# A fused attention, state-space and quantised feed-forward kernel on one core: four weight loads, one centring, the start of the scan loop and part of its schedule are put elsewhere

**Profiler page.** The page is one execution under the profiler, slowest core; times in us unless marked ns, Lnnn a source line. Parts: engine busy times, 40 slices in busy tenths (PEclk is TensorE's granted clock), DMA queues, the critical chain, the costliest instruction groups (busy, mean ns, idle before and its releaser), DMA issues.

```text
span 539.8 us, 5082 instructions
## 1 busy us (share of the span) xinstructions
PE 397.8 (74%) x1484; PEld 222.7 (41%) x1484; DVE 399.8 (74%) x481; ACT 338.3 (63%) x601; POOL 367.3 (68%) x288
## 2 busy tenths in 40 slices
PE   5929999686896585899677599875656686665753
PEld 1303677353553242565343356542323352332523
DVE  3024255622589899989999988989999989879544
ACT  1102544413967876777779857996886786796253
POOL 3002563002878988979998998998789999969401
PEclk9968999968798887999678889998987887778865
DMA  8390000005600003710000470000056100000000
GB/s 314 83 205 10 1 2 0 2 0 185 286 0 5 1 1 128 279 60 4 0 1 17 159 273 21 4 22 0 0 177 231 60 2 22 1 1 0 0 23 22
DMA packets 11547, 35.10 MB, mean 65 GB/s; under 512 B 2320, under 2 KB 6208, under 8 KB 11296
## 3 DMA queue, kind: packets, MB, share of 16 engines
q1 hardware_dynamic: 11120, 33.99, 18.7%
q10 hardware_dynamic: 400, 0.79, 0.4%
HBM read 33.40 MB, written 1.38 MB: 64 GB/s over the span
## 4 chain that ended last, share of the span: by engine, by line
POOL 31%; DVE 11%; PE 9%; issue 9%; ACT 6%; DVEq 0%; ACTq 0%; POOLq 0%
POOL big L465 15%; POOL big L471 10%; DVE PS L1305 5%; PE PS L817 4%; PE PS L593 3%; POOL big L509 2%; ACT PS L1001 2%; DVE big L1314 1%; PE PS L743 1%; DVE big L1320 1%; POOL big L447 1%; DVE big L1399 1%; ACT big L1053 1%; ACT big L1010 1%; PE PS L797 1%
## 5 line engine op out<-in xcount | busy, mean ns | idle before, releaser
L817 PE MATMUL PS<-big,eighth 128*128 128x384 f32 x384 | 170.9, 583 | 74.3 <-POOL big L471 73.2
L1305 DVE TENSOR_TENSOR_SCAN PS<-PS,big 128x768 f32<-128x768 f32 x96 | 168.6, 1756 | 18.5 <-ACT PS L1001 16.2
L465 POOL TENSOR_TENSOR big<-big,bc 128x768 f32<-128x768 f32 x96 | 175.1, 1839 | 0.0
L817 PEld LDWEIGHTS PS<-big,eighth 128*128 128x128 f32 x384 | 81.9, 224 | 144.8 <-POOL big L471 93.6
L471 POOL TENSOR_TENSOR big<-big,bc 128x768 f32<-128x768 f32 x60 | 109.5, 1824 | 37.3 <-DVE big L1314 37.1
L1001 ACT ACTIVATE PS<-big,Aneg 128x384 f32<-128x384 f32 x192 | 103.7, 572 | 39.6 <-DVE big L1320 25.4
L1010 ACT ACTIVATE big<-big,guard,Ahalf 128x380 f32<-128x380 f32 x192 | 122.5, 690 | 0.0
L1314 DVE SCALAR_TENSOR_TENSOR big<-big,PS 128x768 f32<-128x768 f32 x60 | 57.0, 951 | 5.8 <-ACT big L1010 0.5
L430 POOL TENSOR_TENSOR big<-bc,cst_sb 96x1536 f32<-96x1536 f32 x8 | 22.0, 2753 | 56.2 <-ACT bc L911 45.9
L593 PE MATMUL PS<-big,w_in_sb 96*128 96x384 f32 x96 | 42.9, 586 | 5.5 <-DVE big L1266 5.0
L593 PE MATMUL PS<-big 128*64 128x34 f32 (+3 forms) x400 | 43.8, 287 | 0.0
(11 more groups left out here) (152 smaller groups left out, 486.8 us busy)
## 6 DMA issues: line engine op xcount, KB each, us to landing
bc<-bc_rows SPq DMA_DIRECT2D x32, 768.0 KB, 4.4
bc<-in_x_cols_dram SPq DMA_DIRECT2D x3, 512.0 KB, 6.5
bc<-in_x_cols_dram SPq DMA_DIRECT2D x1, 1536.0 KB, 8.7
out_dram<-h SPq DMA_DIRECT2D x4, 288.0 KB, 2.3
big<-in_f_in_dram SPq DMA_DIRECT2D x1, 768.0 KB, 18.0
bc<-in_cw_dram ACTq DMA_DIRECT2D x1, 576.0 KB, 5.7
h<-in_bo_dram SPq DMA_DIRECT2D x3, 192.0 KB, 15.1
w_in_sb<-in_w_in_dram SPq DMA_DIRECT2D x1, 576.0 KB, 13.0
```

The source lines that it names most:

```text
L465: P.tensor_tensor(pair(vR[:, g % VRING]), part(du, q, m).unsqueeze(1).broadcast_to([128, PAIR, QT]), rows_of(g, 0), ALU.mult).then_inc(sem ...
L817: ins = pe.matmul(y_sum, eighth[:, :], vR[:, g % VRING, QT * e:QT * (e + 1)], start=False, stop=True, skip_group_check=True)
L1305: V.tensor_tensor_scan(h_, h_, vR[:, g % VRING], 0.0, ALU.mult, ALU.add).then_inc(sem("scan_done"), 1)
```

**Starting point.**

- median of 3 runs: 541.2 us (537.76 to 542.29)
- the profiled execution's own time: 541.64 us
- its span, first to last instruction: 539.8 us
- busy: DVE, PE, POOL, ACT: 399.8, 397.8, 367.3, 338.3 us
- mean granted clock of TensorE: 0.855 of full speed
- chain that ended last: POOL, DVE, PE, issue, ACT: 31%, 11%, 9%, 9%, 6%

**Task.**

```python
t = conv(x, conv_w, stride 16) + conv_b                  # 16 x 64 x 192
h = softmax(q k^T * scale) v @ wo.T + bo                 # 12 heads of 16
h = concatenate([h, txt], axis=1)                        # 16 x 96 x 192
# state-space part, on layernorm(h)
xi, res = split(xn @ W_in); u = silu(causal_conv(xi))    # 384 channels
delta = softplus(x_dbl[:, :48] @ W_dt + b_dt)
dA_cumsum = exp(cumsum of later deltas * A)
xs = cumsum(delta * u * B * dA_cumsum) / (dA_cumsum + 1e-12)
h += ((xs * C).sum(n) + u * D) * silu(res) @ W_out       # 16 states n
# feed-forward part, on layernorm(h): two bit-linears
# each: rmsnorm * g, activations rounded to 127 levels of their largest, weights to -1, 0, 1
h += bitlinear(silu(gate) * up, w_out, g_out)
```

**Patch.**

1. SyncE issues the two feed-forward weights right behind `wo`, ahead of the nine loads of `bo` and text.
2. `FIRST_MIXER` starts at step 0; steps -6 to -1 are gone, and the stages of quarter 1 lie in steps 0 to 21.
3. `MIXER`: the third convolution tile and all that follows it up to `times_u` come three steps later, and the z stages one or two.
4. `center` of quarters 0 to 2 goes from GpSimd to ScalarE as three activations that give mean minus x; `scale_in` has -127 in place of 127.
5. ScalarE gets three tiny activations that load a function table: Softplus ahead of `x_out(0)`, Exp behind the softplus of quarter 0, Silu in step 103.
6. In quarter 3 VectorE makes the product with C in places 1, 4, 7 of a block of eight, not 1, 4, 6.
7. Each store is split into one of two tiles and one of one tile.

```diff
-VECTOR_C = (1, 4, 6)
+VECTOR_C = ((1, 4, 6), (1, 4, 6), (1, 4, 6), (1, 4, 7))
-             cv0=-26, cv1=-25, cv2=-24, tu0=-25, tu1=-24, tu2=-23, us0=-24, us1=-23, us2=-22, x=-21, x_out=-20,
-             dt0=-19, dt1=-19, dt2=-19, sp=-18, times_u=-16, later0=-14, later1=-11, later2=-9, edges=-6,
+             cv0=-26, cv1=-25, cv2=-21, tu0=-25, tu1=-24, tu2=-20, us0=-24, us1=-23, us2=-19, x=-18, x_out=-17,
+             dt0=-16, dt1=-16, dt2=-16, sp=-15, times_u=-13, later0=-14, later1=-12, later2=-9, edges=-6,
-FIRST_MIXER = dict(stats=-6, root=-6, xn=-5, turn=-5, turned=-4, xi0=-3, xi1=-2, xi2=-2, tap0=0, tap1=0, tap2=1,
+FIRST_MIXER = dict(stats=0, root=1, xn=2, turn=2, turned=3, xi0=3, xi1=4, xi2=4, tap0=4, tap1=5, tap2=5,
-FIRST_STEP, LAST_STEP = -6, STEPS + 33
+FIRST_STEP, LAST_STEP = 0, STEPS + 33
@@ SyncE's loads
             load("wo", wo_sb, wo)
+            load("ffn", f_in_raw, f_in.rearrange("p m n -> p (m n)"))
+            load("ffn", f_out_raw, f_out.rearrange("p m n -> p (m n)"))
...
-            load("ffn", f_in_raw, f_in.rearrange("p m n -> p (m n)"))
-            load("ffn", f_out_raw, f_out.rearrange("p m n -> p (m n)"))
@@ GpSimd
-            def center(q):
-                if q:
-                    job_here(pool, "q1", q - 1, 1)
-                P.tensor_tensor(xq, tiles(q), dmv[:, q, :, 0:1].broadcast_to([128, NTL, D]),
-                                ALU.subtract).then_inc(sem("centered"), 1)
-                P.tensor_scalar(S[:, 6], S[:, 6], 127.0, 0.0, ALU.mult, ALU.add).then_inc(sem("q1_scale"), 1)
+                P.tensor_scalar(S[:, 6], S[:, 6], -127.0, 0.0, ALU.mult, ALU.add).then_inc(sem("q1_scale"), 1)
@@ ScalarE
+            def center(q):
+
+                act.wait_ge(sem("var_ready"), q + 1)
+                if q:
+                    job_here(act, "q1", q - 1, 1)
+                for i in range(NTL):
+                    ins = A.activation(xq[:, i, :], tiles(q, i), ACT.Identity, bias=dmv[:, q, i, 0:1], scale=-1.0)
+                ins.then_inc(sem("centered"), 1)
...
+                        A.activation(warm[:, 2:3], v128[:, 0:1], ACT.Silu)
...
                 if i == 9:
+                    A.activation(warm[:, 0:1], v128[:, 0:1], ACT.Softplus)
                     x_out(0)
...
             for m in range(CT):
                 softplus(0, m)
+            A.activation(warm[:, 1:2], v128[:, 0:1], ACT.Exp)
             for g in range(FIRST_STEP, 0):
                 beside(g)
```

More of the change, by code:

```diff
@@ L60 @@
 PW = PAIR * QT
[L64 removed]
+VECTOR_C = ((1, 4, 6), (1, 4, 6), (1, 4, 6), (1, 4, 7))
 MIXER = dict(stats=-32, root=-31, xn=-30, turn=-29, turned=-28, xi0=-28, xi1=-27, xi2=-27, tap0=-27, tap1=-26, tap2=-26,
[L69 to L71 removed]
+             cv0=-26, cv1=-25, cv2=-21, tu0=-25, tu1=-24, tu2=-20, us0=-24, us1=-23, us2=-19, x=-18, x_out=-17,
+             dt0=-16, dt1=-16, dt2=-16, sp=-15, times_u=-13, later0=-14, later1=-12, later2=-9, edges=-6,
+             z0=-14, z1=-13, z2=-13, tz0=-13, tz1=-12, tz2=-12, zs0=-12, zs1=-11, zs2=-11)
 FFN = dict(yg0=-15, yg1=-7, yg2=1, out0=2, out1=3, add0=4, add1=5, spread=6, root_in=7, center=7, gain_in=8, max_in=10,
@@ L80 @@
 AT.update({(name, q): QSTEPS * (q + 1) + r for q in range(NQ) for name, r in FFN.items()})
-FIRST_MIXER = dict(stats=-6, root=-6, xn=-5, turn=-5, turned=-4, xi0=-3, xi1=-2, xi2=-2, tap0=0, tap1=0, tap2=1,
-                   cv0=1, cv1=2, cv2=2, tu0=2, tu1=3, tu2=3, us0=4, us1=5, us2=5, x=6, x_out=7, dt0=8, dt1=8, dt2=8, sp=9,
-                   times_u=11, later0=12, later1=14, later2=17, edges=19, z0=12, z1=13, z2=14, tz0=13, tz1=14, tz2=15,
-                   zs0=14, zs1=15, zs2=16)
+FIRST_MIXER = dict(stats=0, root=1, xn=2, turn=2, turned=3, xi0=3, xi1=4, xi2=4, tap0=4, tap1=5, tap2=5,
+                   cv0=5, cv1=6, cv2=10, tu0=6, tu1=7, tu2=11, us0=7, us1=9, us2=12, x=13, x_out=14, dt0=15, dt1=15, dt2=15, sp=16,
+                   times_u=18, later0=17, later1=18, later2=19, edges=21, z0=11, z1=12, z2=12, tz0=12, tz1=13, tz2=13,
+                   zs0=13, zs1=14, zs2=15)
 AT.update({(name, 1): g for name, g in FIRST_MIXER.items()})
@@ L89 @@
            ("later2", 0): 7, ("times_u2", 0): 8, ("edges2", 0): 9})
-FIRST_STEP, LAST_STEP = -6, STEPS + 33
+FIRST_STEP, LAST_STEP = 0, STEPS + 33
 def due(name, g):
     return [q for q in range(NQ) if AT.get((name, q)) == g]
-SCALAR_WORK = dict(xn=3, turned=2, tap0=1, tap1=1, tap2=1, tu0=1, tu1=1, tu2=1, tz0=1, tz1=1, tz2=1, x_out=1, sp=6,
+SCALAR_WORK = dict(xn=3, turned=2, tap0=1, tap1=1, tap2=1, tu0=1, tu1=1, tu2=1, tz0=1, tz1=1, tz2=1, x_out=1, sp=6, center=3,
                    quant_in=3, q1_out=2, silu=5, square0=1, square1=1, square2=1, quant_out0=2,
@@ L194, in early_fusion @@
         bmv = sb("bmv", [128, NTL, 2])
+        warm = sb("warm", [128, 3])
         rstd = sb("rstd", [128, NTL])
@@ L297, in on_vector @@
         def on_vector(g):
-            return g % BLOCK in VECTOR_C
+            return g % BLOCK in VECTOR_C[g // QSTEPS]
         def count(vector, g):
@@ L379, in _, with store @@
             load("g", g_out_bc[:, :], g_out.partition_broadcast(128))
-            def store(q):
-                sp.wait_ge(sem("left_f2"), ORDINAL["f2", q, 1])
-                sp.dma_start(out[QB * q:QB * (q + 1)].rearrange("b l d -> (b l) d").rearrange("(i p) d -> p i d", p=128),
-                             tiles(q)).then_inc(sem("out_stored"), 16)
+            def store(q, j):
+                sp.wait_ge(sem("left_f2"), ORDINAL["f2", q, j])
+                t = slice(2, 3) if j else slice(0, 2)
+                sp.dma_start(out[QB * q:QB * (q + 1)].rearrange("b l d -> (b l) d").rearrange("(i p) d -> p i d", p=128)[:, t],
+                             tiles(q, t)).then_inc(sem("out_stored"), 16)
             def rows(q):
@@ L400, in _ @@
                 if q >= 2:
-                    store(q - 2)
-            store(2)
-            store(3)
-            sp.wait_ge(sem("out_stored"), 16 * NQ)
+                    store(q - 2, 0)
+                    store(q - 2, 1)
+            for q in range(NQ - 2, NQ):
+                store(q, 0)
+                store(q, 1)
+            sp.wait_ge(sem("out_stored"), 32 * NQ)
         @block.gpsimd
@@ L552, in beside @@
                     root_in(q)
-                for q in due("center", g):
-                    if q < LAST:
-                        center(q)
                 for q in due("gain_in", g):
@@ L1081, in beside @@
                         softplus(q, m)
+                for q in due("center", g):
+                    if q < LAST:
+                        center(q)
+                    else:
+                        A.activation(warm[:, 2:3], v128[:, 0:1], ACT.Silu)
                 for q in due("quant_in", g):
```

1 line of the change is left out of this document (removed).

**After the run.** Change in run time: -4.4%.

The changed kernel takes **516.3 us** (median of four runs, 514.1 to 519.6) where the kernel before took 540.9 beside it: the ratio is 0.956, with a 95% interval of 0.949 to 0.963. A second series of six gave 514.8 us and 0.958 (0.952 to 0.964). The forecast was 519.0 us, with a range of 513 to 527.

What follows compares the result with a forecast made beforehand. The prediction took the loop as bound by VectorE (0.95 of it), GpSimd close behind. From 541.6 us: loads -10.7, clock -2.5, seam -6.0, loop -1.5, end -1.9, sum -22.6, giving 519.0 us, range 513 to 527.

Steps and rivals of the forecast that it cites:

- Loads: Front: earlier feed-forward weights remove TensorE's wait for VectorE's weight sums, -10.7 us; without that gap TensorE's clock stays high, -2.5.
- Seam: From third softplus to first decay: Exp load follows at once, decay at 132.7 instead of 138.67, -6.0 us (ends -4, -7).
- The table load's drain: Rival: ScalarE stands 1.4 us longer between third softplus and first decay because a table load drains it: 520.4 us, chance 0.03.
- Loop: First to last scan: +1.2 for statistics, -1.2 for centring, -1.5 for the shifted stages, together -1.5 us.
- the new start: Quarter 0: work leaving the seam comes back in the loop; VectorE gets the statistics, +1.2 us, other engines cost nothing.
- The centring: Loop: moving it off GpSimd saves one centring's worth where GpSimd holds VectorE up, in quarter 3, -1.2 us (ends 0, -2.3).
- The table: Loop: later third convolution tile and following stages attack VectorE's waits for TensorE, -1.5 us (ends -5, +5).
- The waits for TensorE at the gate: Loop: VectorE's two waits of 1.4 us for TensorE at the gate were expected to be gone.
- End: Behind the last scan: last guard ends 0.95 us earlier and VectorE makes the last C product, -1.9 us (other end -0.9).
- Quarter 1's chain: Rival: step 24's decay waits for quarter 1's edges; slipping over 7 steps makes the kernel slower, 547 us or more, chance 0.02.
- the loop give back: Rival: steps 4 to 24 stretch or VectorE waits at quarter 1's border, 4 to 11 us: 523 to 530 us, chance 0.14.
- the loop gives more: Rival: all VectorE's waits for TensorE, ScalarE and GpSimd shrink by half of 17 us: 508 to 513 us, chance 0.05.

Runs made afterwards that it cites:

- the old start: The changed kernel with FIRST_MIXER and FIRST_STEP of before, so quarter 1's front again stands ahead of the first scan: 520.2 us, ratio 0.966 to the kernel before.
- two edits: Changed kernel with `keep` copied to PSUM for nine later sums, 512.4 us; then, with sums closer (511.0 us), Silus at step 16 instead of 15, 504.1 us.
- the second alone: The changed kernel with only the three Silus of a quarter at step 16 instead of 15, `keep` staying in SBUF: 514.3 us, ratio 0.959 to the kernel before.
- the kernel with the operand in PSUM: The changed kernel with `keep`, an operand of the later sums, copied by ScalarE into PSUM for quarters 1 to 3: 512.4 us, 511.0 with sums closer.

**Why the prediction was right, point by point.**

- **Loads, forecast -10.7 and -2.5.** The softmax starts 13.4 us earlier, and the run with the loads alone gave 12.8 by the ratio. Both steps held: no wait, and a clock of 1.00. I had feared `f_out` as late as 28.0; it was there at 20.7.
- **Seam, forecast -6.0.** The stretch shrank by 6.1, the first scan came at 120.33 (forecast 120.6). My split was silent on the dummy Exp: with the old start it is worth 1.4, with the new one 0.25.
- **Softplus and Silu tables, forecast 0.** Right by the run without them. **The table load's drain**, a rival, did not show.
- **Loop, forecast -1.5, and 0.95 for the product that leaves it; measured -5.3.** This is the term that was off, by 2.8 us, most of the 3.6 by which the profiled execution (515.4) undercuts the forecast. The parts one by one, each from one profile: the new start was +1.2 and came out between 0 (beside the old start, 89.6 for 89.8) and +1.5 (beside the kernel before, 89.6 for 88.1). The centring was -1.2 and is about -1.1. The table was -1.5 and is 1.5 to 2.5. The product is -0.8. Two parts the forecast did not have: 1.1 at step 48 that goes with TensorE's clock and is luck as far as the forecast is concerned, and 0.9 at step 89, where VectorE waits 1.6 us for ScalarE instead of 2.5. That 0.9 does not come back in any of the runs that undo one part of the change, so its cause stays open.
- **The form of that sum.** I counted work added to VectorE at full price and waits removed as a small remainder. In truth VectorE's idle time fell by 9.7 us and its work rose by 4.5. That rise is mostly not the work of the change (1.2 for the statistics less 0.95 for the product) but the later sums standing still beside GpSimd, 17.2 to 22.0 us for the eleven in the loop. The forecast's premise that VectorE is 0.95 of the loop and only 17 us can be won was also a little off: by the busy times of the earlier trace rows it is 0.93, with 26.7 us idle, of which 17 are waits.
- **The waits for TensorE at the gate, forecast gone.** Wrong: 1.4 us at step 49 and 0.7 at step 25 are left. The third convolution tile was not their cause, since it moved away and the 1.4 stayed; what is, no run shows.
- **End, forecast -1.9.** 1.5 in the stretch from the last scan, and 0.8 to 0.95 ahead of it: -2.3 to -2.4 in the profile. The chain is worth 2.0. Undone alone it cost more, through the clock. The split of the stores, forecast 0, was never undone alone; it is inside this term.
- **Rivals.** Quarter 1's chain was not late (quarters 0 and 1 together 180.7 for 180.9), nor did the loop give back; "the loop gives more", to which I gave 0.05, is what half happened: the waits shrank even more than it says, from 17.4 to 7.5 us, and VectorE's standing still beside GpSimd took half of the gain. That the total came out so near is in part this balance of two things that the forecast did not have.

**What to carry to other kernels.**

An instruction whose duration varies although its shape does not is a row to open at once: minimum and maximum of one line told here what the mean hid, and moving one operand took some 3 us off the loop. When the engine that bounds a loop gets faster, look up which engine is next and in which step before expecting the gain; here two edits gave about 4 and 6 us one on the other, and the second alone at most 2. And before an edit is held to be the cause of a few microseconds in one profile, look whether another kernel without that edit shows them at the same steps, and what TensorE's clock was there.

**What the runs showed of the hardware.**

- VectorE's scan with both operands in SBUF does not share with GpSimd but waits: 0.92 us alone, 2.89 beside an instruction of GpSimd that had 2.07 us to go. GpSimd seems to wait in turn when it comes second: its product by B takes 1.80 to 2.48 us in the changed kernel, and at most 1.84 in all 96 of the kernel with the operand in PSUM.
- Executions of nearly the same program differ in where TensorE's clock is low, and that reaches the engines behind it: over steps 45 to 47 it was 0.84 in seven profiles, with no wait at the next scan, and 0.72 to 0.74 in six, with a wait of VectorE of 0.9 to 1.4 us.
- The same 18 products took 3.17 us at a granted clock of 1.00, and 5.74 us in a profile in which the clock was 0.54 over them.
- A load of a function table takes 1.28 us on ScalarE and the next activation starts 0.01 us behind it.
